# Emptying a DRAM row table in 4 KB pieces instead of 44 KB pieces

## The chip, the cores and the metric

The kernel runs on one core of a Trainium2 chip. The metric is the device time in microseconds (us) of one launch. Beside the times stands one execution that was profiled.

## The reference

A post-LayerNorm decoder layer on x of 16 batches of 100 tokens of width 256, in float32:

```python
x = layernorm(x + self_attention(x))            # 16 heads of 16, rotary
x = layernorm(x + cross_attention(x, ctx_1024)) # 16 heads of 64, causal and length mask
x = layernorm(x + moe(x))                       # 14 experts, each token goes to its best one

# moe, for a token row h:
logits = h @ router_w
e = argmax(logits); weight = softmax(logits)[e]
out = (gelu(h @ w1[e] + b1[e]) @ w2[e] + b2[e]) * weight
```

## The kernel before

The 1600 tokens are worked on in 13 tiles of 125 rows (the last has 100). One plan, a list of 1727 steps written out by hand (`STEPS`), gives the order of work; every engine walks through it in order and does the steps that are its own, with semaphores between the engines. The first part of the kernel is both attentions, the router and the placing of rows; the second part (`experts_block`) runs the experts over blocks of 128 rows.

Between the two lies a table in DRAM, `rows` ("expert_rows", line 408): 15 regions (14 experts and a spare) of CAP = 1664 rows, each row 258 words of 4 B (1032 B): the token's 256 values, its weight and its token number. POOL scatters each tile's rows into it with an indirect DMA at a computed place (step `scatter`, line 1019). The places that no token takes must hold a row whose token number is out of range, so that the later store of results drops it. So the whole table is filled with such empty rows before any scatter: 13 copies from the constant `c_empty` (lines 401 to 403), one for each block of 128 rows in all 15 regions at once. The function `empty(j)` (line 1034) issues copy j from ACT's DMA queue; it is called in ACT's step `o_hi`, after the self-attention's output of batch j + 2 has been copied out of PSUM (line 1130), for batches 2 to 14. Nothing else is issued on ACT's DMA queue but four small loads at the very start. Two copies share a semaphore, `emptied[j // 2]`.

Who waits for these copies: only `scatter` on POOL. Scatter n waits for the copies that cover the first 125 n + 125 rows of a region, in pairs:

```python
for j in range((TT * n + size(n) - 1) // P // 2 + 1):
    wait(emptied[j], 16 * min(2, CAP // P - 2 * j))
```

so scatter 0 waits for copies 0 and 1, and scatter 12, the last, for all.

What else moves at the same time: SP's queue issues the loads of x tiles (`load_x`, line 816, one tile of `xs` per step), of context tiles (`load_c`, line 829, into `cs`), and the moves of V (`move`, line 836): V is projected into `v_tile` (two column halves, copied out of PSUM by ACT, line 1084, or DVE, line 1269) and then moved from the tiles' rows to the batches' rows in `vX`, SBUF to SBUF. The next V tile may be copied into `v_tile` only when the moves of the tile before have landed (`ready_to_take`, kind "V"), and the cross-attention's product `pv.x` (line 1687) waits for the moves of its batch. The Q projection is at line 1515. Weights are loaded at line 813 at the start; the b2 vectors of the experts are broadcast to all partitions at lines 915 and 917.

Of the kernel before, what the change touches and what calls it, by code (L numbers as in the profile page):

```python
# [16 lines left out]
B, T, D = 16, 100, 256  # L17
# [5 lines left out]
NE, F = 14, 512  # L23
P = 128
# [16 lines left out]
OUT_OF_RANGE = 4096  # L41
CAP = P * ((B * T - 1) // P + 1)
ROW = D + 2
# [2 lines left out]
INSERTED = 2  # L46
LR = 4
INSERT_FROM = 10
OB = 2
KB = 2  # L50
KM = 512 // (KB * T)
# [211 lines left out]
def size(t):  # L263

    return min(TT, B * T - TT * t)
# [109 lines left out]
def post_ln_decoder(nc, x, ctx, lens, qkv_w, qkv_b, out_w, out_b, WQ, bQ, WK, bK, WV, bV, WO, bO,  # L375
# [13 lines left out]
    def const(name, a):  # L389
        return nc.inline_tensor(np.ascontiguousarray(a, np.float32), name=name).ap()  # L390
# [7 lines left out]
    c_less = const("c_less", np.tile(np.arange(NE) - P, (TT, 1)))  # L398
    c_experts_before = const("c_experts_before", np.tile(np.triu(np.ones((NE, NE)), 1).T.reshape(1, -1), (P, 1)))
    c_token = nc.inline_tensor(np.ascontiguousarray(np.arange(TT)[:, None] + TT * np.arange(NT)[None, :], np.int32), name="c_token").ap()  # L400
    empty_row = np.zeros((P, ROW), np.float32)
    empty_row[:, D + 1:] = np.full((P, 1), OUT_OF_RANGE, np.int32).view(np.float32)
    c_empty = const("c_empty", empty_row)
    c_filled = const("c_filled", np.tile(P * (1 + np.arange(MORE))[None, :], (P, 1)))

# [2 lines left out]
    rows = nc.dram_tensor("expert_rows", [(NE + 1) * CAP, ROW], F32, kind="Internal").ap()  # L408
# [8 lines left out]
    with top:  # L417
        def sem(name):
            return top.enter_context(nc.semaphore(name))
# [75 lines left out]
        with att:  # L495
# [100 lines left out]
            emptied = [sem(f"emptied{j}") for j in range((CAP // P + 1) // 2)]  # L596
# [88 lines left out]
            def hot_of(t, e):  # L685


                k = INSERTED * (t - INSERT_FROM) + e
                return (qk, rot)[k // UH][0:size(t), k % UH * P:(k % UH + 1) * P]
# [115 lines left out]
            def _(sp):  # L805
# [96 lines left out]
                for k in range(Y2S):  # L902
                    wait(scattered[k], 16 * len(range(k, INSERT_FROM, Y2S)))
                wait(*ln_done.at(("ln", "s", NT - 1)))
# [15 lines left out]
            def _(pool):  # L920
# [40 lines left out]
                def do(step):  # L961
# [47 lines left out]
                    elif kind == "scatter":  # L1009
# [5 lines left out]
                        wait(*ln_done.at(("ln", "x", n)))  # L1015
                        if n >= INSERT_FROM:

# [8 lines left out]
            def _(act):  # L1026
# [5 lines left out]
                act.dma_start(qkv_bias[0:1, :], qkv_b.rearrange("(o n) -> o n", o=1)).then_inc(bias_in, 16)  # L1032
                act.dma_start(out_bias[0:1, :], out_b.rearrange("(o n) -> o n", o=1)).then_inc(bias_in, 16)
                def empty(j):
                    chunk = rows.rearrange("(e j r) w -> e j (r w)", e=NE + 1, r=P)[:, j, :]
                    act.dma_start(chunk, c_empty.rearrange("(o r) w -> o (r w)", o=1).broadcast_to([NE + 1, P * ROW])).then_inc(emptied[j // 2], 16)

                def do(step):
                    kind, n = step[0], step[-1]
# [75 lines left out]
                    elif kind == "o_hi":  # L1115
# [13 lines left out]
                        if side == "s" and c == 1 and 2 <= b <= CAP // P + 1:  # L1129
                            empty(b - 2)  # L1130
# [21 lines left out]
            def _(dve):  # L1152
# [3 lines left out]
                def do(step):  # L1156
# [188 lines left out]
                    elif kind == "seal_out":  # L1345
# [4 lines left out]
                        wait(padded, 1)  # L1350
                        so = so_far[0:1, 2 * (INSERT_FROM // 2 % 2), 0:SEALED]
                        took.mark(dve.scalar_tensor_tensor(out=so, in0=pad[:, :], scalar=0.0, in1=so, op0=ALU.max, op1=ALU.add), step)
# [32 lines left out]
                    elif kind == "count":  # L1385
# [5 lines left out]
                        if n:  # L1391
                            wait(*counted.at(("count", n - 1)))
                            wait(*projected.at(("rank", n - 1)))
                        if n == INSERT_FROM // 2:
                            wait(*took.at(("seal_out", 0)))
# [25 lines left out]
            def _(pe):  # L1421
# [12 lines left out]
                def do(step):  # L1434
# [90 lines left out]
                    elif kind == "seal":  # L1525


                        wait(route_set, 3)
                        wait(*counted.at(("count", INSERT_FROM // 2 - 1)))
                        i = pe.matmul(ps[:, 0:NE], ones_b[:, :], so_far[:, 2 * (INSERT_FROM // 2 % 2), :], start=True, stop=True)  # L1530
# [170 lines left out]
def experts_block(nc, top, sem, sb, bank, ident, iota, half_power, rows, ones_b, chosen_sum, experts_before, filled_c,  # L1701
# [3 lines left out]
    FT = F // P  # L1705
    ALWAYS = NE + OB
    NBLK = NE + MORE
    LATER = range(ALWAYS, NBLK, OB)
    READY = SEALED + INSERTED
# [74 lines left out]
    def in_use(engine, first):  # L1784
        return engine.value_load(used_i[0:1, first - NE:first - NE + 1]) > 0
# [4 lines left out]
    def _(sp):  # L1790
# [10 lines left out]
        def load_more(n):  # L1801
            i = n - NE
            e = sp.value_load(expert_i[0:1, i:i + 1], min_val=0, max_val=NE - 1)
            at = sp.value_load(home_i[0:1, i:i + 1], min_val=0, max_val=(NE + 1) * (CAP // P) - 1)
            if i >= AHEAD:

                sp.wait_ge(*(x_of(n - AHEAD)[1:]))
                sp.wait_ge(*(w_of(n - AHEAD)[0][1:]))

            sp.wait_ge(res_ready, i + 1)  # L1810
            sp.wait_ge(out_stored[i % SLOTS_R], 16 * (i // SLOTS_R + 1))
            sp.dma_start(xin[:, i, :], blocks_of_rows[bass.ds(at, 1)].rearrange("o r w -> r (o w)")).then_inc(x_more_in[n % AHEAD], 16)

            sp.wait_ge(fc2_ready, i + 1)
            sp.dma_start(w1s[i][:, :, :], w1[bass.ds(e, 1)].rearrange("o (c p) f -> p (o c) f", p=P)).then_inc(w_more_in[n % AHEAD], 16)
            sp.dma_start(w2s[i][:, :, :], w2[bass.ds(e, 1)].rearrange("o (c p) d -> p (o c) d", p=P)).then_inc(w_more_in[n % AHEAD], 16)
# [3 lines left out]
        for first in LATER:  # L1820
            with sp.If(in_use(sp, first)):
                for n in range(first, first + OB):
                    load_more(n)

    @block.tensor
    def _(pe):
        pe.matmul(count_bank[:, 0:NE], ones_b[:, :], chosen_sum, start=True, stop=True).then_inc(counts_ready, 1)

        def turn_x(n):
            x, s, count = x_of(n)  # L1830
            pe.wait_ge(s, count)
            for c in range(KC):
                i = pe.transpose(xT_bank[n % 2][:, c * P:(c + 1) * P], x[:, c * P:(c + 1) * P], ident[:, :])
            i.then_inc(xT_ready, 1)
# [21 lines left out]
        def run(blocks, after):  # L1856

            for n in blocks:
                fc1(n)
                for k in after(n):  # L1860
                    turn_x(k)
                if n > blocks[0]:
                    fc2(n - 1)
            fc2(blocks[-1])
# [3 lines left out]
        for first in LATER:  # L1868
            with pe.If(in_use(pe, first)):
                for n in range(first, first + OB):  # L1870
                    turn_x(n)
                run(list(range(first, first + OB)), lambda n: ())

    @block.scalar
    def _(act):

        def take_x(n):
            if n < READY:

                act.copy(xTs[:, n % SLOTS_X, 0, :], xT_bank[n - SEALED][:, 0:P])  # L1880
                act.copy(xTs[:, n % SLOTS_X, 1, :], h_bank[n - SEALED][:, 0:P]).then_inc(xT_taken, 1)  # L1881
                return
            act.wait_ge(xT_ready, n + 1 - READY)
            act.copy(xTs[:, n % SLOTS_X, :, :].rearrange("p c t -> p (c t)"), xT_bank[n % 2][:, 0:D]).then_inc(xT_taken, 1)
# [23 lines left out]
        for first in LATER:  # L1908
            with act.If(in_use(act, first)):
                for n in range(first, first + OB):  # L1910
                    take_x(n)
# [132 lines left out]
```

## Time and profile before

| | us |
|---|---|
| median of 3 runs | 490.98 |
| lowest, highest | 490.39, 491.58 |
| the profiled execution, its own time | 492.36 |
| its span | 490.6 |
| TensorE (PE) busy | 455.9 |
| VectorE (DVE) busy | 344.0 |
| ScalarE (ACT) busy | 309.1 |
| GpSimd (POOL) busy | 217.6 |

In the rows below PE is the matmul side of TensorE and PEld its weight loads, SP the engine that only issues DMAs; "ACTq", "SPq" and "PEq" are the sequencers of ACT, SP and PE. L1036 is line 1036 of the kernel. "out<-in" names the tiles that an instruction writes and reads, and xN is a count. An idle time is put down to what ended it; "issue" is time in which an engine waited for nothing that the profile shows. A DMA has two times: how long its issue took on the engine that issued it, and how long after the issue it had landed. Queue q10 is ACT's, q1 SP's, q0 POOL's.

### The profile page before, as it was taken

The page shows a single profiled execution, that of the slowest core. Times are in us where ns is not written, and L with a number is a line of the kernel's source. Part 1 is how long each engine was busy: PE and PEld are TensorE (multiplying, and loading weights), DVE is VectorE, ACT ScalarE, POOL GpSimd, SP SyncE. Part 2 cuts the span into 40 slices and gives each one's busy share as a digit, 9 for nine tenths or more (in the row PEclk, how much of TensorE's full clock was granted, in tenths as well). Part 3 has the DMA queues.
Part 4 walks back from the last instruction along what each step waited for, and adds up shares of the span by engine and source line. Part 5 has one row for each costly group of instructions (what it writes and reads, how often), then busy time and mean ns, then how long its engine had stood idle before and what let it go on. Part 6 is the DMA issues. An engine that isn't in the chain of part 4 may idle for free.

```text
span 490.6 us, 12729 instructions
## 1 busy us (share of the span) xinstructions
PE 455.9 (93%) x4467; PEld 394.1 (80%) x4467; DVE 344.0 (70%) x967; ACT 309.1 (63%) x1407; POOL 217.6 (44%) x300
## 2 busy tenths in 40 slices
PE   4768899999999999999999999999999999899991
PEld 2657688887878888888878988888889888799980
DVE  2796968966797776994688597686475565666553
ACT  3447866887679867787387866686762864433430
POOL 1256844354334542742364426656132444254442
PEclk9988999999999999999999999999999999999996
DMA  5771253461141404635243214241012793799910
GB/s 169 179 177 35 67 190 127 184 218 49 68 165 28 175 24 140 229 74 172 89 152 133 74 34 178 74 158 48 31 40 79 238 373 109 210 378 372 360 37 18
DMA packets 43548, 69.32 MB, mean 141 GB/s; under 512 B 12289, under 2 KB 33782, under 8 KB 42765
## 3 DMA queue, kind: packets, MB, share of 16 engines
q1 hardware_dynamic: 40084, 39.30, 26.0%
q10 hardware_dynamic: 930, 25.83, 14.6%
q0 software_dynamic: 2464, 3.31, 2.2%
q8 instruction: 38, 0.62, 0.5%
q14 instruction: 32, 0.26, 0.2%
HBM read 58.57 MB, written 29.77 MB: 180 GB/s over the span
## 4 chain that ended last, share of the span: by engine, by line
PE 75%; DVE 8%; DMA 5%; issue 4%; POOL 3%; ACT 3%; SPq 0%; POOLq 0%; ACTq 0%; DVEq 0%
PE bank L1430 25%; PE bank L1658 8%; PE bank L1515 8%; PE bank L1853 5%; PE bank L1842 5%; PE bank L1647 5%; PE bank L1687 5%; PE bank L1474 2%; PE bank L1679 2%; PE bank L1624 2%; PE bank L1642 2%; DMA expert_rows<-y,place_i 1%; ACT probs L1105 1%; DMA vX<-v_tile 1%; DVE rot L1210 1%
## 5 line engine op out<-in xcount | busy, mean ns | idle before, releaser
L997 POOL TENSOR_TENSOR probs<-probs,row_inv 100x400 f32<-100x400 f32 x128 | 114.3, 908 | 156.2 <-DVE row_inv L1247 156.1
L1105 ACT ACTIVATE probs<-bank,neg_max 100x100 f32<-100x100 f32 x512 | 169.7, 368 | 20.3 <-DVE neg_max L1242 16.8
L1105 ACT ACTIVATION_READ_ACCUMULATOR probs<-bank,neg_max 100x1 f32 x512 | 117.8, 230 | 0.0
L1242 DVE TENSOR_REDUCE neg_max<-bank 100x4 f32<-100x400 f32 x128 | 68.8, 561 | 15.6 <-PE bank L1624 9.7
L1658 PE MATMUL bank<-ident,probs 100*100 100x100 f32 x512 | 67.0, 253 | 1.1 <-POOL probs L997 0.7
L1658 PEld LDWEIGHTS bank<-ident,probs 100*100 100x100 f32 x512 | 50.7, 129 | 11.4 <-issue 2.9
L1114 ACT COPY probsT<-bank 100x400 f32<-100x400 f32 x62 | 31.0, 501 | 34.3 <-PE bank L1658 32.4
L1515 PE MATMUL bank<-yT,W_Q 128*128 128x250 f32 (+1 forms) x224 | 49.4, 363 | 0.2 <-ACT v_tile L1084 0.2
L1254 DVE COPY probsT<-bank 100x400 f32<-100x400 f32 x66 | 37.4, 567 | 15.0 <-PE bank L1658 13.8
L1430 PE MATMUL bank<-cT_h,W_K 128*128 128x250 f32 (+1 forms) x224 | 44.6, 286 | 0.6 <-DVE cT_l L1178 0.6
L1515 PEld LDWEIGHTS bank<-yT,W_Q 128*128 128x128 f32 x224 | 38.8, 190 | 4.6 <-ACT v_tile L1084 0.5
L1430 PE MATMUL bank<-W_O,oX_h 128*125 128x256 f32 (+1 forms) x224 | 41.2, 284 | 0.0
L1894 ACT ACTIVATE hT<-bank,b1c 128x128 f32<-128x128 f32 x64 | 18.3, 368 | 34.0 <-PE bank L1842 34.0
L1430 PE MATMUL bank<-W_V,cT_h 128*125 128x512 f32 (+1 forms) x104 | 36.3, 432 | 1.0 <-DVE v_tile L1269 0.9
L1430 PEld LDWEIGHTS bank<-cT_h,W_K 128*128 128x128 f32 x224 | 36.0, 190 | 1.0 <-DVE W_K L1161 0.9
L1430 PE MATMUL bank<-W_self,xT_h 128*100 128x256 f32 (+2 forms) x116 | 31.3, 357 | 4.0 <-DVE kX L1168 3.9
L1430 PEld LDWEIGHTS bank<-W_O,oX_h 128*125 128x125 f32 (+1 forms) x224 | 33.8, 184 | 0.2
L1842 PEld LDWEIGHTS bank<-xTs,w 128*128 128x128 f32 x256 | 30.6, 192 | 1.6 <-issue 1.0
L1842 PE MATMUL bank<-xTs,w 128*128 128x128 f32 x256 | 31.0, 275 | 0.7 <-ACT xTs L1881 0.4
L1430 PE MATMUL bank<-W_O,oX_l 128*125 128x256 f32 (+1 forms) x112 | 31.4, 280 | 0.0
L1430 PE MATMUL bank<-cT_l,W_K 128*128 128x250 f32 (+1 forms) x112 | 31.2, 278 | 0.0
L1647 PE MATMUL bank<-kX,qX 64*100 64x100 f32 x512 | 30.4, 258 | 0.0
(195 smaller groups left out, 965.1 us busy)
## 6 DMA issues: line engine op xcount, KB each, us to landing
expert_rows<-c_empty ACTq DMA_DIRECT2D x13, 1935.0 KB, 8.9
w<-in_L_ffn_w_dram SPq DMA_DIRECT2D x36, 512.0 KB, 9.7
vX<-v_tile SPq DMA_DIRECT2D x14, 200.0 KB
vX<-v_tile SPq DMA_DIRECT2D x12, 150.0 KB
xs<-in_x_dram SPq DMA_DIRECT2D x12, 125.0 KB
vX<-v_tile SPq DMA_DIRECT2D x12, 100.0 KB
kX<-in_L_xattn_WK_dram SPq DMA_DIRECT2D x2, 512.0 KB, 5.8
qX<-in_L_xattn_WV_dram SPq DMA_DIRECT2D x2, 512.0 KB, 6.2
```

The costliest lines, as they stand in the source:

```text
L997: probs_ready.mark(pool.tensor_tensor(v, v, r, ALU.mult), step)
L1105: i = act.activation(probs[:, k % SLOTS, w], sc_bank[p % 2 * 2 + u][0:T, w], ACT.Exp, bias=neg_max[:, k % SLOTS, h:h + 1], accum_out=row_s ...
L1114: copied[kind].mark(act.copy(probsT[:, k % SLOTS, :], pt_bank[0:T, 0:UW]), step)
L1242: max_ready.mark(dve.tensor_reduce(neg_max[:, k % SLOTS, :], src, AX_X, ALU.max, negate=True), step)
L1254: copied[kind].mark(dve.tensor_copy(probsT[:, k % SLOTS, :], pt_bank[0:T, 0:UW]), step)
L1430: i = pe.matmul(ps, lefts[a][k], rights[b][k], start=(k == 0 and q == 0), stop=(k == n - 1 and q == 2))
L1515: i = pe.matmul(ps[:, h * w:(h + 1) * w], W_Q[:, c, m * P:(m + 1) * P], yT[:, c, 0:w], start=(c == 0), stop=(c == KC - 1))
L1647: i = pe.matmul(two[u][0:T, h * T:(h + 1) * T], qX[r, c * UH + h, t], kX[r, c * UH + h, t], start=False, stop=(h == UH - 1), skip_group_ch ...
L1658: i = pe.transpose(pt_bank[0:T, h * T:(h + 1) * T], probs[:, k % SLOTS, h * T:(h + 1) * T], ident[0:T, 0:T])
L1687: i = pe.matmul(pv_bank[r:r + DK, col:col + T], vX[:, b % 2, head * DK:(head + 1) * DK], probsT[:, k[c][u], h * T:(h + 1) * T], start=True ...
L1842: i = pe.matmul(h_bank[n % 2][:, f * P:(f + 1) * P], w[:, c, f * P:(f + 1) * P], xTs[:, n % SLOTS_X, c, :], start=(c == 0), stop=(c == KC ...
L1853: i = pe.matmul(y_bank[n % 2][:, 0:D], hT[:, n % SLOTS_X, f, :], w[:, f, :], start=(f == 0), stop=(f == FT - 1))
```

## The change

The source of the copies, `c_empty`, becomes four empty rows (4128 B) instead of 128, and each copy of 15 regions of 128 rows is written as 15 x 32 blocks of four rows, every block read from the same four rows. The bytes written, the number of copies, their queue, their place in the order and their semaphores stay as they are.

```diff
+EMPTY_ROWS = 4
...
-    empty_row = np.zeros((P, ROW), np.float32)
-    empty_row[:, D + 1:] = np.full((P, 1), OUT_OF_RANGE, np.int32).view(np.float32)
+    empty_row = np.zeros((EMPTY_ROWS, ROW), np.float32)
+    empty_row[:, D + 1:] = np.full((EMPTY_ROWS, 1), OUT_OF_RANGE, np.int32).view(np.float32)
     c_empty = const("c_empty", empty_row)
...
                 def empty(j):
-                    chunk = rows.rearrange("(e j r) w -> e j (r w)", e=NE + 1, r=P)[:, j, :]
-                    act.dma_start(chunk, c_empty.rearrange("(o r) w -> o (r w)", o=1).broadcast_to([NE + 1, P * ROW])).then_inc(emptied[j // 2], 16)
+                    chunk = rows.rearrange("(e j k r) w -> e j k (r w)", e=NE + 1, k=P // EMPTY_ROWS, r=EMPTY_ROWS)[:, j, :, :]
+                    act.dma_start(chunk, c_empty.rearrange("(o k r) w -> o k (r w)", o=1, k=1).broadcast_to([NE + 1, P // EMPTY_ROWS, EMPTY_ROWS * ROW])).then_inc(emptied[j // 2], 16)
```

A region's 128 rows are 132,096 B in one piece in the table; the old copies moved them as three pieces of 44,032 B.

## Rows read from the trace of the kernel before

**Rows 1.** The page: the span, and busy us, share and instructions by engine.
```profile
span 490.6 us, 12729 instructions
PE 455.9 (93%) x4467; PEld 394.1 (80%) x4467; DVE 344.0 (70%) x967; ACT 309.1 (63%) x1407; POOL 217.6 (44%) x300
```

**Rows 2.** The page: the chain that ended last, by engine and by line.
```profile
PE 75%; DVE 8%; DMA 5%; issue 4%; POOL 3%; ACT 3%; SPq 0%; POOLq 0%; ACTq 0%; DVEq 0%
PE bank L1430 25%; PE bank L1658 8%; PE bank L1515 8%; PE bank L1853 5%; PE bank L1842 5%; PE bank L1647 5%; PE bank L1687 5%; PE bank L1474 2%; PE bank L1679 2%; PE bank L1624 2%; PE bank L1642 2%; DMA expert_rows<-y,place_i 1%; ACT probs L1105 1%; DMA vX<-v_tile 1%; DVE rot L1210 1%
```

**Rows 3.** Line 1036, the copies: issue ns min/median/max, first and last start; landing.
```profile
L1036 ACTq DMA_DIRECT2D expert_rows<-c_empty x13: 852/861/965, 67.6 to 316.9; - x13
...
DMA to landing us min/median/max: 8.2/8.9/10.5
```

**Rows 4.** Stretch 67:330: its us; busy PE, PEld, DVE, ACT, POOL; clock; DMA; GB/s.
```profile
67.00:330.00 263.00, 259.79 (x2790) 223.33 (x2778) 203.67 (x557) 195.29 (x953) 121.18 (x153) 1.00 0.37 126
```

**Rows 5.** Waits of 67 to 330 us: us in total, times, longest.
```profile
PE bank L1602 <- DVE so_far L1398: 1.1, 2, 0.8
...
PE bank L1430 <- DVE oS_l L1260: 0.2, 1, 0.2
...
ACT v_tile L1084 <- DMA vX<-v_tile: 1.5, 1, 1.5
...
ACT v_tile L1084 <- issue: 0.6, 1, 0.6
ACT probs L1105 <- issue: 0.4, 1, 0.4
...
POOL y L1008 <- DMA expert_rows<-y,place_i: 0.3, 1, 0.3
```

**Rows 6.** DMA of 67 to 330 us: ACT's queue, packets, MB, share of 16 engines.
```profile
q10 hardware_dynamic: 780, 25.76, 27.2%
```

**Rows 7.** DMA of 408 to 412.5 us, the last b2 broadcast alone: the same columns.
```profile
q1 hardware_dynamic: 144, 0.79, 43.5%
```

**Rows 8.** DMA of 338 to 344 us: POOL's queue, scatters, the same columns.
```profile
q0 software_dynamic: 225, 0.25, 15.6%
```

**Rows 9.** Line 1019, the scatters: all thirteen, then the one at 163.7 us.
```profile
L1019 POOL DMA_INDIRECT expert_rows<-y,place_i x13: 992/1280/1415, 163.7 to 416.7; - x13
...
DMA to landing us min/median/max: 2.7/4.6/11.1
...
DMA to landing us min/median/max: 10.7/10.7/10.7
```

**Rows 10.** Timeline of ACT's queue: three of the thirteen issues, start us and us.
```profile
81.61 0.86 ACTq L1036 DMA_DIRECT2D expert_rows<-c_empty  x1
...
191.29 0.86 ACTq L1036 DMA_DIRECT2D expert_rows<-c_empty  x1
...
201.16 0.86 ACTq L1036 DMA_DIRECT2D expert_rows<-c_empty  x1
```

**Rows 11.** Issues of loads on SP: ns min/median/max, first and last start us.
```profile
L813 SPq DMA_DIRECT2D kX<-in_L_xattn_WK_dram x2: 413/498/582, 8.2 to 8.7; - x2
L813 SPq DMA_DIRECT2D qX<-in_L_xattn_WV_dram x2: 1018/1526/2035, 13.3 to 14.4; - x2
L813 SPq DMA_DIRECT2D W_Q<-in_L_xattn_WQ_dram x2: 383/1886/3389, 24.1 to 24.5; - x2
...
L816 SPq DMA_DIRECT2D xs<-in_x_dram x13: 258/263/392, 0.7 to 252.0; - x13
```

**Rows 12.** Chain at 107.6 us, and timeline behind it (idle before and its releaser).
```profile
107.59 6.21 DMA vX<-v_tile
...
113.88 0.59 ACT L1084 COPY v_tile<-bank 125x512 f32<-125x512 f32 x1 [1.48 <-DMA vX<-v_tile]
...
114.52 0.48 PE L1515 MATMUL bank<-yT,W_Q 128*128 128x250 f32 x1 [0.24 <-ACT v_tile L1084]
```

## The prediction

> **What bounds the kernel now.** I read the page's busy shares first. TensorE is busy 455.9 of 490.6 us and every other engine has at least 30% of the span free [rows 1]. The reader is to see that only a change which makes TensorE wait less, or more, can move the time. The chain that ended last says the same by line: 75% of it is TensorE, 5% is DMA, and none of its named pieces is the emptying of the row table [rows 2].
>
> Then the stretches. The thirteen emptying copies are issued between 67.6 and 316.9 us [rows 3], so the stretch that matters is 67 to 330 us. In it TensorE is busy 259.79 of 263 us at a granted clock of 1.00, the 2.4 GHz level [rows 4]. The difference, 3.2 us or 0.65% of the span, is all that any change to the copies can give back there. ACT is busy 195.29 us of the same stretch (74%), DVE 203.67 us (77%).
>
> Third, the waits of that stretch: what ended them. Of the engines' waits only two are put down to a transfer: ACT's copy into v_tile waited once, 1.5 us, for a move of V rows, and POOL waited 0.3 us for a scatter [rows 5]. TensorE's own, six lines from 1.1 down to 0.2 us, name VectorE and ScalarE, never a transfer [rows 5].
>
> **What the change does, part by part.**
>
> *The transfer itself.* Each copy writes 15 regions (14 experts and one spare) of 128 rows of 1032 B, 1,981,440 B. Before, a region is three pieces of 44,032 B; after, 32 pieces of 4,128 B, so 480 pieces instead of 45. Nothing is removed from the program: 13 issues stay 13 issues on the same queue at the same places, with the same semaphores. The price now: in the stretch the queue of these copies moved 25.76 MB in 27.2% of 16 engines' time [rows 6]. 0.272 x 16 x 263 = 1145 us, so 22.5 KB/us per engine and 88 us of engine time per copy; 780 packets [rows 6] are 60 per copy, the 45 pieces and 15 small ones, as if 15 engines closed their part, one per region; shared by 15 engines it is 5.9 us, inside a median landing of 8.9 us after the issue [rows 3].
>
> No row shows a copy of this shape, so its cost is bounded from both sides. The nearest favourable row is the broadcast of b2: 768 KB, every one of 128 partitions reading the same 6 KB, 43.5% of 16 engines over 4.5 us [rows 7], which is 31.3 us for 0.79 MB, 25 KB/us per engine. It also bears on the new source: all 480 pieces read the same 4 KB, and here many reads of one 6 KB place were no slower than the copies are now. At that rate a copy needs 79 us of engine time, 5.2 us on 15 engines, and lands after 8.9 - 0.6 = 8.3 us. The unfavourable row is the scatter, which also writes rows of the table: 0.25 MB in 15.6% of 16 engines over 6 us [rows 8], 16.7 KB/us; at that rate a copy takes 7.9 us and lands after 10.9 us. I take 8.3 us, because the broadcast is like the new copy in piece size and in re-reading its source, and the scatter's share holds its small packets too. Either value costs nothing on the path: the first scatter starts at 163.7 us [rows 9] and waits only for the first two copies, issued at 67.6 and 81.6 us [rows 3, 10]; the last scatter starts at 416.7 us [rows 9] and waits for the copy of 316.9 us. The cover is over 70 us each time.
>
> The Trainium skill speaks against the change here: Perfetto Trace Analysis, section DMA Optimizations, says that larger transfers use HBM better and counts batching up to 4 or 8 KB as the gain. By it the 44 KB pieces should be at least as good as 4 KB ones; the broadcast's 25 KB/us against 22.5 does not bear that out here, and neither value reaches the time.
>
> *The issues on ACT.* They take 852 to 965 ns, median 861 [rows 3], while ACT's own work goes on: the idle time of ACT that no release explains is only 0.6 + 0.4 = 1.0 us in the stretch [rows 5]. Whether 480 pieces take longer to issue than 45 the trace of this queue does not show. SP's weight loads bound it: a 512 KB load in 1024 runs of 512 B took 413 ns, one in 2048 runs of 256 B took 383 ns, but the second of each of three pairs, issued right behind the first, took 582, 2035 and 3389 ns [rows 11]. The count alone does not lengthen an issue; a full queue does. The copies are alone on their queue, the nearest pair is 9.9 us apart by their issues (191.29 and 201.16 us) [rows 10] and 8.3 us is enough to drain one. So I take 861 ns again, a cost of nothing. Below: an issue as short as a load of x, 263 ns [rows 11], could return at most the 1.0 us of ACT's idle time. Above: 1018 ns, the slower first load [rows 11], adds 0.16 x 13 = 2.0 us of ACT time, 1.5 us of it on the path if it passes in ACT's share of 74%.
>
> *The transfers beside the copies.* A 44 KB piece holds an engine 44.0/22.5 = 2.0 us, a 4.1 KB one 0.16 us at the new rate. Small transfers caught between them are late now: the scatter at 163.7 us landed after 10.7 us, where the median of all thirteen is 4.6 [rows 9], and the move issued at 107.6 us, 4 us behind a copy, stands on the chain with 6.21 us [rows 12]. That move is the 1.5 us of ACT: its copy into v_tile began late, and behind it TensorE's Q product lost 0.24 us [rows 12]. If the shorter pieces let that move through 2 us or more sooner, ACT no longer waits and TensorE gains 0.24 us; what is late next there is TensorE's own order of work. The other late transfers are waited for by nobody but POOL's 0.3 us, so they give nothing.
>
> The Trainium skill has a rule against even this: DMA: Bandwidth & Descriptors, section Queues, rings and completion order, says that an engine takes turns between queues only after a whole packet, of typically 9 to 17 descriptors. By it several 4 KB pieces could still be drained in one turn and the move would stay late; the sum would then be 0 instead of -0.24 us.
>
> **The sum.** 0 for the copies, 0 for the issues, -0.24 us for the late move. Against the profiled execution, 492.36 us (span 490.6 and 1.8 us around it), that is 492.1. That execution was 1.4 us above the median of the runs, 490.98; carried over to it the forecast is 490.7 us, no change that can be measured. About 0.2%, 1.0 us, is what a measurement of this kernel can tell from no change.
>
> **The rivals.**
> 1. *Faster: the short pieces free more than the one stall.* All transfers caught beside copies come earlier, and with them V rows, residuals and context tiles; small gaps of TensorE that the waits put down to engines would close because those engines were held by a transfer further back. For it: there are several such transfers, landing up to 11.1 us after the issue [rows 9]. Against it: nearly nobody waits for them [rows 5]. Price: half of the 3.2 us gap, 490.98 - 1.6 = 489.4 us. Its ceiling is 487.8.
> 2. *Slower: the issue grows on ACT.* If generating 480 pieces holds ACT's queue as the second weight load held SP's, each issue takes, say, the median of W_Q's two, 1886 ns [rows 11]: 1.0 us more, 13.3 us of ACT time, 74% of it on the path: 491.0 + 9.9 = 500.9. It decides from 0.11 us per issue: 0.11 x 13 x 0.74 = 1.0 us. For it: ACT feeds TensorE with every exp, and an issue beyond about 0.9 us is no longer hidden. Against it: 1024 and 2048 runs issued in 0.4 us on an empty queue.
> 3. *Slower: one 4 KB source is a slow source.* If 15 engines reading the same 4 KB were held to half the rate, a copy would land after 8.9 + 5.9 = 14.8 us; the moves that run into copies would meet twice as many. Each further us at the one place where a move is waited for costs nearly a us: up to 6 us, 497. Against it: the broadcast of b2.
> 4. *The change does not do what it says:* pieces are joined again on their way, or turns are taken in groups. Then nothing moves: 491.0, inside the forecast.
>
> **How the numbers follow.** Forecast with rival 4: 0.69, its own range 490.0 to 491.9 us. Rival 1: 0.17, around 489.4. Rival 2: 0.10, from 492 upward, mostly by a small growth of the issue. Rival 3: 0.04. So faster 0.17, same 0.69, slower 0.14. The range reaches down to rival 1's middle, 489.3, and up past the 1.5 us bound of the slower issue, 490.7 + 1.5 = 492.2, to 492.6; under a tenth is left out on either side.
>
> **What would show it.** Right: 13 issues of about 0.86 us; a landing near 8.3 us; 13 x (480 + 15) = 6435 packets on that queue in the stretch where there were 780; TensorE again near 260 busy in 263 us; the 1.5 us wait of ACT gone and the scatters' longest landing well below 11.1 us. Wrong: issues over 1 us with new "issue" idle time ahead of ACT's exp (rival 2); landings of 12 us and more (rival 3); TensorE's gap between 67 and 330 us under 2 us (rival 1); the landings of moves and scatters unchanged (rival 4).

## The result, and the profile after

| | before | after |
|---|---|---|
| median of 8 runs each, us | 491.28 | 496.92 |
| lowest to highest, us | 490.24 to 493.22 | 494.48 to 497.98 |
| ratio of after to before, 95% interval | | 1.0100 (1.0072 to 1.0128) |
| the profiled execution, its own time, us | 492.36 | 495.7 |
| its span, us | 490.6 | 493.9 |

The changed kernel is 1% slower, where no measurable change was forecast. The two traces differ by 3.3 us of span, the medians by 5.6 us; experiment 10 comes back to that gap. Everything below line 48 stands one line further down: the copies are L1037, the copy into v_tile is ACT L1085, the Q product is PE L1516.

The page of after: span, busy time of the engines, the chain by engine and by line (they answer to [rows 1, 2]).

```profile
span 493.9 us, 12729 instructions
...
PE 457.7 (93%) x4467; PEld 395.0 (80%) x4467; DVE 344.5 (70%) x967; ACT 309.0 (63%) x1407; POOL 217.7 (44%) x300
...
PE 70%; DVE 9%; DMA 7%; issue 5%; POOL 4%; ACT 2%; SPq 0%; POOLq 0%; ACTq 0%; DVEq 0%
PE bank L1431 22%; PE bank L1516 8%; PE bank L1659 7%; PE bank L1854 5%; PE bank L1843 5%; PE bank L1688 5%; PE bank L1648 5%; DMA vX<-v_tile 4%; PE bank L1475 2%; PE bank L1680 2%; POOL probs L998 2%; PE bank L1625 2%; PE bank L1643 1%; DMA expert_rows<-y,place_i 1%; ACT probs L1106 1%
```

The busy times hardly move: no engine has more work. In the chain, DMA went from 5% to 7% and "DMA vX<-v_tile", the move of V rows, from 1% to 4%. The emptying copies themselves still do not appear in it.

The copies of after by line: issue ns min/median/max, first and last start, landing ([rows 3]).

```profile
L1037 ACTq DMA_DIRECT2D expert_rows<-c_empty x13: 852/861/966, 67.3 to 320.4; - x13
...
DMA to landing us min/median/max: 11.3/12.0/14.0
```

The DMA view of after, 67 to 330 us: ACT's queue, packets, MB, share of 16 engines ([rows 6]).

```profile
q10 hardware_dynamic: 6340, 25.43, 35.9%
```

The issue is as it was, and the pieces are really 4 KB ones: 6340 packets where there were 780 (the last copy ends at 334.4 us, outside the stretch). But they are slower: 0.359 x 16 x 263 = 1511 us of engine time for 25.43 MB is 16.8 KB/us per engine, against 22.5, and a copy lands after 12.0 us instead of 8.9.

Where TensorE lost its time shows when the span is cut into stretches: first the kernel before, then after (columns as in [rows 4]: stretch, its length, busy PE, PEld, DVE, ACT, POOL, clock, DMA, GB/s).

```profile
67.00:114.00 47.00, 46.44 (x523) 39.36 (x512) 37.06 (x96) 36.32 (x185) 21.35 (x27) 1.00 0.52 184
114.00:120.00 6.00, 5.76 (x46) 4.65 (x45) 5.41 (x13) 4.64 (x21) 2.66 (x5) 1.00 0.22 62
120.00:330.00 210.00, 207.58 (x2226) 179.33 (x2223) 161.20 (x450) 154.34 (x748) 97.17 (x124) 1.00 0.35 115
```

```profile
67.00:114.00 47.00, 46.42 (x508) 39.10 (x500) 37.39 (x97) 35.90 (x182) 21.62 (x28) 1.00 0.64 182
114.00:120.00 6.00, 3.68 (x16) 2.85 (x18) 2.79 (x7) 3.98 (x19) 0.73 (x1) 0.72 0.13 40
120.00:330.00 210.00, 207.39 (x2223) 179.34 (x2219) 161.09 (x449) 152.05 (x734) 96.59 (x121) 1.00 0.41 113
...
116.00:119.40 3.40, 3.08 (x8) 2.52 (x8) 2.20 (x5) 3.20 (x17) 0.00 (x0) 0.51 0.11 30
```

Only one of the three stretches differs: six microseconds from 114 to 120, in which TensorE is busy 3.68 instead of 5.76 us, at a granted clock of 0.72 instead of 1.00. Thirteen slow copies, and the loss of this trace stands nearly all at one place.

That place in the chain of after, and in the timelines of ACT and TensorE (start us, us; in brackets the idle time and what ended it; [rows 12] is the same place before).

```profile
107.29 8.32 DMA vX<-v_tile
```

```profile
115.68 0.59 ACT L1085 COPY v_tile<-bank 125x512 f32<-125x512 f32 x1 [3.58 <-DMA vX<-v_tile]
...
116.32 3.43 PE L1516 MATMUL bank<-yT,W_Q 128*128 128x250 f32 x8 [2.34 <-ACT v_tile L1085]
```

A copy is issued at 103.1 us and lands after 12.3 us, at 115.4; before it was issued at 103.4 and landed after 10.2, at 113.6. The move behind it takes 8.32 us instead of 6.21 and lands at 115.61 instead of 113.80, each time 0.2 us after the copy. The move did not get in between the short pieces. Its queue is SP's, q1, and in the queues of 107.3 to 113.0 us it has no packet at all:

```profile
q10 hardware_dynamic: 297, 1.21, 65.6%
q8 instruction: 1, 0.02, 1.0%
```

So for 5.7 us 297 packets of the copy were started and none of the move. In experiment 3, where no copy stands ahead, 19 packets of the same move had started 1.6 us after its issue.

From 115.4 us every step hands the 2.1 us on undiminished: ACT's wait goes from 1.48 to 3.58 us, TensorE's from 0.24 to 2.34 us, because the next Q product needs the PSUM bank that ACT's copy into v_tile frees. Then comes a second loss: the eight Q products take 3.43 us instead of 1.96, as the granted clock in 116.0 to 119.4 us is 0.51, the 1.2 GHz level, where before it stayed at 1.00. So the first P.V product after them starts at 119.68 us where it started at 116.41, 3.3 us late, and the two spans differ by 3.3 us. (2.1 and 1.5 are 3.6; the changed kernel had come to this place 0.3 us earlier, as the start of its first copy shows, 67.3 against 67.6 us.)

### The profile page after: what moved, and what is told of

The parts are those of the page before. It is cut to its first block, busy times and chain, and to the rows that moved or that the text cites. A ratio compares the mean times of both kernels' runs of the same rounds, so it can differ in the third digit from the quotient of the medians.

```text
span 493.9 us, 12729 instructions
## 1 busy us (share of the span) xinstructions
PE 457.7 (93%) x4467; PEld 395.0 (80%) x4467; DVE 344.5 (70%) x967; ACT 309.0 (63%) x1407; POOL 217.7 (44%) x300
## 4 chain that ended last, share of the span: by engine, by line
PE 70%; DVE 9%; DMA 7%; issue 5%; POOL 4%; ACT 2%; SPq 0%; POOLq 0%; ACTq 0%; DVEq 0%
PE bank L1431 22%; PE bank L1516 8%; PE bank L1659 7%; PE bank L1854 5%; PE bank L1843 5%; PE bank L1688 5%; PE bank L1648 5%; DMA vX<-v_tile 4%; PE bank L1475 2%; PE bank L1680 2%; POOL probs L998 2%; PE bank L1625 2%; PE bank L1643 1%; DMA expert_rows<-y,place_i 1%; ACT probs L1106 1%
## 5 line engine op out<-in xcount | busy, mean ns | idle before, releaser
L1516 PE MATMUL bank<-yT,W_Q 128*128 128x250 f32 (+1 forms) x224 | 50.8, 371 | 2.3 <-ACT v_tile L1085 2.3
L1255 DVE COPY probsT<-bank 100x400 f32<-100x400 f32 x66 | 37.5, 568 | 16.1 <-PE bank L1659 14.9
L1516 PEld LDWEIGHTS bank<-yT,W_Q 128*128 128x128 f32 x224 | 39.8, 195 | 7.0 <-ACT v_tile L1085 2.6
L1431 PE MATMUL bank<-W_self,xT_h 128*100 128x256 f32 (+2 forms) x116 | 32.9, 373 | 4.0 <-DVE kX L1169 3.9
L1431 PE MATMUL bank<-W_V,cT_h 128*125 128x512 f32 (+1 forms) x104 | 34.8, 416 | 0.8 <-DVE v_tile L1270 0.5
```

The source lines that it names most:

```text
L1255: copied[kind].mark(dve.tensor_copy(probsT[:, k % SLOTS, :], pt_bank[0:T, 0:UW]), step)
L1431: i = pe.matmul(ps, lefts[a][k], rights[b][k], start=(k == 0 and q == 0), stop=(k == n - 1 and q == 2))
L1516: i = pe.matmul(ps[:, h * w:(h + 1) * w], W_Q[:, c, m * P:(m + 1) * P], yT[:, c, 0:w], start=(c == 0), stop=(c == KC - 1))
```

## The experiments

All kernels compute the whole result. Diffs are against the changed kernel unless said otherwise; times stand beside the kernel before on the same chip, and of a long line only the part that changes is shown. The ratio with its interval is not made from the two medians and can differ a little from their quotient. Two questions had to be settled. Why is the copy slower: because its pieces are short (theory P), or because all pieces read one 4 KB place (theory S)? And is the one late move, with the half clock behind it, the whole loss (theory A), or do slow copies also cost elsewhere (theory B)? The expectations of 3 and 4 call A theory C and B theory W.

**1. Same writes, a source of 128 rows.** Block k of a region reads rows 4k to 4k + 3 of a 128-row source.

```diff
-    empty_row = np.zeros((EMPTY_ROWS, ROW), np.float32)
+    empty_row = np.zeros((P, ROW), np.float32)
...
-c_empty.rearrange("(o k r) w -> o k (r w)", o=1, k=1)
+c_empty.rearrange("(o k r) w -> o k (r w)", o=1, k=P // EMPTY_ROWS)
```

> Pieces of 4,128 B as in the changed kernel, but read from a source of 128 rows again (32 different places of 4 KB), so only the source differs from the changed kernel. Theory S (one 4 KB source, read by all engines at once, is a slow source): the copies' landing falls from 12.0 us back to 8.3 to 9.0 us, the queue's share in the stretch 67 to 330 us from 36% to 25 to 27%, and the time to 490.5 to 491.5 us. Theory P (a short piece costs more per byte, wherever it is read from): landing stays at 11.5 to 12.5 us and the time at 495 to 498 us.

Measured: 491.12 us against 490.70, ratio 0.9995 (0.9976 to 1.0013). But the trace says that this was no test. The copies of this kernel (landing) and its ACT queue, 67 to 330 us:

```profile
DMA to landing us min/median/max: 8.1/8.5/10.5
```

```profile
q10 hardware_dynamic: 780, 25.76, 27.1%
```

780 packets, as in the kernel before: blocks that adjoin in source and target are joined again into pieces of 44 KB. It is the old kernel in another notation, and tells P and S apart in nothing. That was rival 4 of the prediction, for this edit.

**2. Blocks of 32 rows (33 KB), one 33 KB source.** `EMPTY_ROWS = 32`.

> EMPTY_ROWS = 32: pieces of 33 KB, all 60 of a copy read from the same 33 KB. Theory P: nearly the old pieces, so landing near 8.9 us and 490.5 to 491.5 us. Theory S: the source is shared by all engines as in the changed kernel, though eight times longer; if sharing itself is what costs, landing is 11 to 12 us and the time 494 to 498 us; if only a source as short as 4 KB costs, this run cannot tell the two theories apart.

Measured: 491.43 us, 1.0010 (0.9992 to 1.0027); landing 9.6 us, ACT's wait 1.93 us, TensorE's 0.69. Pieces nearly as long as the old ones, from a source a quarter as big as the old: hardly a difference. Again both theories can live with it.

**3 and 4. No copy ahead of the late move.** The copy that was issued after batch 5's output, 4 us ahead of the move, is left out there, and the copies from it on come one batch later; in 3 on the changed kernel, in 4 on the kernel before.

```diff
-                        if side == "s" and c == 1 and 2 <= b <= CAP // P + 1:
-                            empty(b - 2)
+                        if side == "s" and c == 1 and 2 <= b <= CAP // P + 2 and b != 5:
+                            empty(b - 2 if b < 5 else b - 3)
```

> The changed kernel, but no copy is issued in ACT's step of batch 5 (at 103 us); the copies from the fourth on move one batch later, and the last is issued at batch 15. Theory C (the whole loss is the one move of V rows at 107 us that lands behind the copy of 103 us, with the slow clock that follows TensorE's wait): TensorE's 2.3 us wait and the half clock after it are gone, time 490.0 to 491.3 us, ratio to before 0.998 to 1.001. Theory W (thirteen slower copies cost a little everywhere): the loss shrinks by no more than a third, 494 to 496 us.

> The kernel before with the same shift of the copies. Theory C: the small wait of that place (0.24 us of TensorE) goes, 490.5 to 491.3 us, ratio 0.998 to 1.000, so the long pieces too wait at that place and only there. Theory W: no change at all, ratio 1.000.

Measured: 3 took 491.75 us against 490.70, 1.0028 (1.0009 to 1.0047), with copies as slow as ever (landing 12.1 us); that is above the 1.001 of C and far below the 494 us of W. 4 took 491.07 us, 1.0003 (0.9988 to 1.0017). The timelines of 3 at the place:

```profile
111.36 0.58 ACT L1085 COPY v_tile<-bank 125x512 f32<-125x512 f32 x1
...
113.19 1.86 PE L1516 MATMUL bank<-yT,W_Q 128*128 128x250 f32 x8
```

Neither engine waits, the clock of 114 to 120 us is 1.00, and about three quarters of the loss is gone with the slow copies still there: theory A for most of it. And 4 shows that there was nothing measurable to win: the 1.48 us of ACT and 0.24 us of TensorE before, taken away whole, bring no time outside an interval of 0.6 us less to 0.8 us more.

**5. 4 KB pieces from 32 places.** The source has 32 blocks of five rows, of which four are read; the gaps keep the pieces apart.

```diff
-    empty_row = np.zeros((EMPTY_ROWS, ROW), np.float32)
+    empty_row = np.zeros((P // EMPTY_ROWS * (EMPTY_ROWS + 1), ROW), np.float32)
...
-c_empty.rearrange("(o k r) w -> o k (r w)", o=1, k=1)
+c_empty.rearrange("(o k r) w -> o k (r w)", o=1, r=EMPTY_ROWS + 1)[:, :, 0:EMPTY_ROWS * ROW]
```

> Pieces of 4,128 B, each of a region's 32 pieces from a place of its own: the source is 32 blocks of five rows, of which four are read, so that the pieces cannot be joined into longer ones as they were with 128 adjoining rows. Packets on the queue must be 6435 in the stretch. Theory S (one 4 KB source is slow): landing 8.3 to 9.5 us, time 490.5 to 491.5 us. Theory P (the short piece itself costs): landing 11.5 to 12.5 us, time 495 to 498 us.

Measured: 492.04 us against 490.91, 1.0012 (0.9989 to 1.0036). Landing, ACT's queue in 67 to 330 us, and ACT at the place:

```profile
DMA to landing us min/median/max: 8.2/9.2/12.0
```

```profile
q10 hardware_dynamic: 6435, 25.76, 27.6%
```

```profile
111.41 0.59 ACT L1085 COPY v_tile<-bank 125x512 f32<-125x512 f32 x1 [0.92 <-DMA vX<-v_tile]
```

This is the test that 1 was meant to be. The pieces are 4 KB (6435 packets, 13 x 495), and the rate is 25.76 MB in 0.276 x 16 x 263 = 1161 us, 22.2 KB/us, practically that of the 44 KB pieces. Theory P falls; S stands. It also answers the hope behind the change: that copy was issued at 101.5 us and landed after 9.5, at 111.0, and ACT went on at 111.41, so the move still came in at the copy's end, pieces of 4 KB or not.

**6. Sixteen engines.** Blocks outside, regions inside, so that the slowest dimension is 32 and not 15.

```diff
-"(e j k r) w -> e j k (r w)", e=NE + 1, k=P // EMPTY_ROWS, r=EMPTY_ROWS)[:, j, :, :]
+"(e j k r) w -> k e j (r w)", e=NE + 1, k=P // EMPTY_ROWS, r=EMPTY_ROWS)[:, :, j, :]
...
-.broadcast_to([NE + 1, P // EMPTY_ROWS, EMPTY_ROWS * ROW])
+.broadcast_to([P // EMPTY_ROWS, NE + 1, EMPTY_ROWS * ROW])
```

> The changed kernel with the 32 blocks as the outer index and the 15 regions as the inner one; the same 480 pieces from the same 4 KB, in another order and perhaps on 16 engines (496 packets per copy) instead of 15. Theory P: landing times 15/16, 11.0 to 11.8 us, time 494 to 498 us. Theory S: one more reader of the same place does not help, 12 us or more, 495 to 499 us. If the order in which the regions are written matters, landing changes by more than 1 us either way.

Measured: 495.02 us against 490.91, 1.0068 (1.0035 to 1.0101). The copies by line, and ACT's queue in 67 to 330 us:

```profile
L1037 ACTq DMA_DIRECT2D expert_rows<-c_empty x13: 557/575/667, 69.0 to 321.3; - x13
...
DMA to landing us min/median/max: 11.1/11.6/13.5
```

```profile
q10 hardware_dynamic: 6309, 25.25, 40.2%
```

One engine more does not raise the rate: 0.402 x 16 x 263 = 1692 us for 25.25 MB is 14.9 KB/us per engine, times 16 engines 239 KB/us in all, where the changed kernel has 16.8 x 15 = 252. With 5 beside it, the engines share a limit, that of the place they read. The issue, though, fell from 861 to 575 ns. By the landing alone S missed: 11.6 us lies where P had put it, but of the 0.4 us gained the issue is 0.29. The order of the writes changed along with the number of engines.

**7. Blocks of 16 rows (16.5 KB), one source.** `EMPTY_ROWS = 16`.

> EMPTY_ROWS = 16: pieces of 16.5 KB, all 120 from the same 16.5 KB. Theory P with a fixed price per piece, from 8.9 us with 3 pieces per region and 12.0 with 32: 0.11 us per piece, so 8 pieces land after 9.4 us and the time is 491 to 492 us. Theory S: between 9.6 (33 KB source) and 12.0 us (4 KB source) by how much shorter the source is, 10 to 11 us, 492 to 494 us.

Measured: 492.02 us, 1.0012 (0.9989 to 1.0034); landing 9.8 us, 26.9% of 16 engines for 25.76 MB (22.8 KB/us), ACT's wait 1.82 us, TensorE's 0.58. The landing lies between the 9.4 us of P and the 10 to 11 of S. At 16.5 KB one shared place no longer holds the engines back.

**8. Blocks of one row (1 KB), one source.** `EMPTY_ROWS = 1`.

> EMPTY_ROWS = 1: pieces of 1 KB, 128 per region, all from the same 1 KB. Theory P: 0.11 us per piece, 12.0 + 96 x 0.11 = 22 us landing; Theory S: at least 15 us. In either case the copies overlap each other more and the time is 500 us or more, if other queues still wait behind them; if engines change queues after some pieces, the moves' landing stays near 8 us although the copy takes twice as long, and the time stays at 495 to 498 us.

Measured: 661.22 us, 1.3424 (1.3348 to 1.3499); the profiled execution took 669.35 us. Its copies by line, ACT's queue in 67 to 330 us, and waits of that stretch (us in total, times, longest):

```profile
L1037 ACTq DMA_DIRECT2D expert_rows<-c_empty x13: 853/961/24165, 67.5 to 469.1; - x13
...
DMA to landing us min/median/max: 36.1/60.6/91.2
```

```profile
q10 hardware_dynamic: 14306, 14.65, 60.3%
```

```profile
ACT qX L1094 <- issue: 23.4, 1, 23.4
...
DVE v_tile L1270 <- DMA vX<-v_tile: 14.8, 1, 14.8
...
PE bank L1475 <- DMA xs<-in_x_dram: 13.0, 1, 13.0
...
PE bank L1688 <- DMA vX<-v_tile: 7.1, 1, 7.1
```

14.65 MB in 0.603 x 16 x 263 = 2537 us is 5.8 KB/us per engine, 87 in all. Neither expectation foresaw landings of 60.6 us. The copies overlap each other, an issue is held for 24 us with ACT behind it, and moves and loads come late. Piece and place shrink together here, so 87 is not the place's limit alone.

**9. A place of its own for each region.** 15 places of 4 KB, each read 32 times, by the engine of its region.

```diff
-    empty_row = np.zeros((EMPTY_ROWS, ROW), np.float32)
+    empty_row = np.zeros(((NE + 1) * (EMPTY_ROWS + 1), ROW), np.float32)
...
-c_empty.rearrange("(o k r) w -> o k (r w)", o=1, k=1)
+c_empty.rearrange("(e k r) w -> e k (r w)", k=1, r=EMPTY_ROWS + 1)[:, :, 0:EMPTY_ROWS * ROW]
```

> The changed kernel's 15 x 32 pieces of 4,128 B, but region e reads its 32 pieces from a 4,128 B place of its own: 15 places, each read 32 times by whichever engine serves that region, where the changed kernel has one place for all and the kernel of 32 places landed after a median of 9.2 us. It tells two readings of the slow source apart. Reading R, a place is slow because the same 4 KB is read again and again (32 times by one engine in a row): landing near the changed kernel's 12.0 us, ACT's copy into v_tile at about 111 to 116 us waits 3 to 3.6 us, TensorE's Q product behind it waits about 2.3 us, time near 496.9 us (1.0%% slower). Reading T, a place is slow because fifteen engines read it at one time: landing near 9.2 us, ACT's wait near 1 us, no wait of TensorE there, time within 0.2%% of the kernel before. In both, 6435 packets on the queue between 67 and 330 us and issues of about 0.86 us.

Measured: 491.79 us against 491.96, 1.0002 (0.9972 to 1.0032). Landing, and ACT's queue in 67 to 330 us:

```profile
DMA to landing us min/median/max: 9.0/9.6/12.0
```

```profile
q10 hardware_dynamic: 6433, 25.76, 28.5%
```

1199 us of engine time, 21.5 KB/us. An engine that reads the same 4 KB 32 times is hardly slowed, 21.5 against 22.5; fifteen engines reading one 4 KB at one time is what is slow. Reading T, not R. ACT's wait was 1.92 us, though, and TensorE's 0.68, where T expected 1 us and none: the copy ahead of the move landed after 10.5 us here.

**10 and 11. The changed kernel again, and experiment 3's kernel again.**

> The changed kernel as it stands, in more rounds, beside the same kernel with the shifted order of copies. The medians so far say 5.6 us slower (ratio 1.0072 to 1.0128), the two profiled traces 3.3 us (2.1 us of waiting and about 1.2 us of the eight Q products at half clock). If all of the loss is the one late move and what follows it, the ratio comes out near 1.007 and the trace shows the same place: ACT's wait about 3.6 us, TensorE's about 2.3 us, the eight Q products about 3.4 us. If there is a further loss that the traces do not show, the ratio stays near 1.010 or above.

> The changed kernel with the shifted copies (no copy ahead of the late move) once more, in more rounds. If the late move and its half clock are the whole loss, the ratio is 1.000 to 1.001. If slow copies cost something elsewhere as well, it is near 1.003 again, as measured the first time (1.0009 to 1.0047), with no wait of TensorE for the move at about 112 us in the trace.

Measured: 10 took 497.76 us against 491.05, 1.0105 (1.0059 to 1.0151); 11 took 491.66 us, 1.0010 (0.9990 to 1.0030). The ratio of 10 is the one that its expectation gave to a further loss. Its copies by line, and the place in its chain and its timelines:

```profile
L1037 ACTq DMA_DIRECT2D expert_rows<-c_empty x13: 852/861/960, 66.4 to 320.7; - x13
```

```profile
106.39 9.37 DMA vX<-v_tile
```

```profile
115.84 0.58 ACT L1085 COPY v_tile<-bank 125x512 f32<-125x512 f32 x1 [4.64 <-DMA vX<-v_tile]
...
116.48 3.38 PE L1516 MATMUL bank<-yT,W_Q 128*128 128x250 f32 x8 [3.40 <-ACT v_tile L1085]
```

The same place a microsecond worse: the copy ahead landed after 13.4 us and TensorE stood for 3.40 us. The spans, 493.9 and 495.5 us, are only 3.3 and 4.9 us above the kernel before, but they hold a start that differs between executions whatever the copies are: the first copy goes out at 67.6 us before, 67.3 after, 66.4 in 10, 65.5 in 1 and 69.0 in 4 (granted clock of the first 67 us in 1 and 4: 0.97 and 0.92). From the first copy to the end the kernel before takes 490.6 - 67.6 = 423.0 us, the changed one 426.6 and 429.1, so 3.6 and 6.1 us more, while 1 to 5, 7, 9 and 11 take 422.2 to 423.8. The two ratios, 1.0100 and 1.0105 of some 491 us, are 4.9 and 5.2 us. What 11 has left is not to be told from nothing, so the shift removes nine tenths of the loss by the medians of 10 and 11, with an interval that reaches from about 0.7 to all of it, and about three quarters by experiment 3.

In both traces of the changed kernel a second, small place appears that the first reading had passed over, VectorE's copy into v_tile at about 335 us (after, then 10):

```profile
334.67 0.69 DVE L1270 COPY v_tile<-bank 125x512 f32<-125x512 f32 x1 [0.79 <-DMA vX<-v_tile]
```

```profile
335.59 0.69 DVE L1270 COPY v_tile<-bank 125x512 f32<-125x512 f32 x1 [1.45 <-DMA vX<-v_tile]
```

It waits for a move behind the copy of 320 us: 0.8 to 1.4 us in each of the five executions in which all engines read one 4 KB place and a copy goes out there (the changed kernel twice, 3, 6, 11), and not at all in the kernel before, 1, 2, 4, 5, 7 and 9. TensorE lost 0.7 us by it in 10. And the shift makes a place of its own: the copy that now goes out last, at 338.4 us in 3 and 337.5 in 11, has a move behind it, for which ACT waited 1.49 us in 3 and, in 11, this long:

```profile
351.95 0.59 ACT L1085 COPY v_tile<-bank 125x512 f32<-125x512 f32 x1 [2.07 <-DMA vX<-v_tile]
```

In 4, with the old pieces, it did not wait there.

**12. Both places cleared.** Copies after batches 1 to 4, 6 to 13 and 15.

```diff
-                        if side == "s" and c == 1 and 2 <= b <= CAP // P + 1:
-                            empty(b - 2)
+                        if side == "s" and c == 1 and 1 <= b <= CAP // P + 2 and b not in (5, 14):
+                            empty(b - 1 if b < 5 else b - 2 if b < 14 else b - 3)
```

> The changed kernel with its slow copies, but the batches after which a copy is issued are 1 to 4, 6 to 13 and 15: none ahead of the move at about 107 us (batch 5) and none ahead of the one at about 325 us (batch 14). In the four executions seen with slow copies in those places, VectorE's copy into v_tile at about 330 us waited 0.8 to 1.4 us for a move; in none of the seven others did it wait. If these two late moves are all that the slow copies cost, no wait for a V move is left between 67 and 345 us, and the ratio is 0.999 to 1.001. If slow copies also cost something that no wait names, the ratio stays at 1.001 to 1.003 as with the shift of the first place alone. The landing of the copies stays near 12 us in both.

Measured: 493.90 us against 491.12, 1.0048 (1.0028 to 1.0068): worse than 11, and neither expectation held. Both v_tile waits are gone, but the one at 356 us is there (1.58 us), the first copy now goes out at 57.5 us, and TensorE's timeline shows a new wait:

```profile
71.17 0.40 PE L1475 MATMUL bank<-ident,xs 125*128 125x125 f32 x2 [1.37 <-DMA xs<-in_x_dram]
```

A load of x, issued at 66.5 us, had come behind that copy, which landed at 70.6. A copy as fast as the old ones, 8.2 to 10.5 us, would have landed by 65.7 to 68.0; the old pieces in this order were not run. Theory A, taken as "these two moves and nothing else", falls with it: in each place seen, a slow copy cost where it stood ahead of a transfer that somebody waited for. No version beat the kernel before.

## Why the prediction was wrong

*What bounds the kernel.* TensorE does, as read, and the 3.2 us of idle time were rightly the ceiling of a gain. They say nothing of what a loss can cost.

*The transfer: the step that failed first.* I chose between two rows, 25 KB/us by the broadcast of b2 [rows 7] and 16.7 KB/us by the scatter [rows 8], and took the first, for a landing of 8.3 us. Measured: 16.8 KB/us and 12.0 us. The unfavourable row gave the rate almost exactly, by accident, as the scatter does not read one small place, and even so its landing, 10.9 us, was 1.1 us short. What I compared in the broadcast was its re-reading, not its demand on the place: 31.3 us of engine time in 4.5 us is 7 engines at once on the mean, 175 KB/us from its 6 KB, while the new copy's 15 engines at the old rate would ask 22.5 x 15 = 337 KB/us of its 4 KB and got 252. Experiment 9 shows that re-reading by itself was not the question.

*"Either value costs nothing on the path": the step that turned the miss into a loss.* I followed the copy's landing to those who wait for it, the scatters, over 70 us later; that cover held. But a transfer also costs those queued behind it, and the prediction itself had the row: a move 4 us behind a copy, with ACT and TensorE waiting for it [rows 12]. Rival 3 priced just that ("each further us at the one place where a move is waited for costs nearly a us"), and the sum left it out.

*The late move: wrong in sign.* Shorter pieces were to let the move through, for -0.24 us. They do not: for 5.7 us no packet of it started. With a copy ahead of the move, the move lands at that copy's end, whatever the pieces:

| kernel | piece, source | copy landed at | move landed at | ACT waited | TensorE waited | 8 Q products |
|---|---|---|---|---|---|---|
| before | 44 KB, 132 KB | 113.6 | 113.80 | 1.48 | 0.24 | 1.96 |
| 2 | 33 KB, 33 KB | 113.5 | 113.72 | 1.93 | 0.69 | 1.96 |
| 7 | 16.5 KB, 16.5 KB | 113.7 | 114.04 | 1.82 | 0.58 | 1.96 |
| 9 | 4 KB, 15 places | 115.3 | 115.62 | 1.92 | 0.68 | 1.96 |
| 6 | 4 KB, one, 16 engines | 116.5 | 116.79 | 3.17 | 1.93 | 2.70 |
| after | 4 KB, one | 115.4 | 115.61 | 3.58 | 2.34 | 3.43 |
| 10 | 4 KB, one | 115.6 | 115.76 | 4.64 | 3.40 | 3.38 |

(us; the first column of times is the start of the issue plus its landing, the second the chain's start of the move plus its length.) The Trainium skill's rule against the gain, DMA: Bandwidth & Descriptors, section Queues, rings and completion order, that an engine changes queues only after a whole packet, pointed the right way. The move lagged 0.2 to 0.4 us behind the copy's end in all seven; where the turns between the queues lie, no run shows. The scatters' longest landing, too, stayed at 11.1 us. And experiment 4 shows that even a full success would have brought nothing to measure.

*The issues.* Right: 852/861/966 ns with 480 pieces, as with 45, and no new idle time on ACT. Rival 2 did not happen. Its mechanism appeared only in experiment 8, where earlier copies were still under way.

*Larger transfers.* The Trainium skill's rule in Perfetto Trace Analysis, section DMA Optimizations, which I set aside, had the sign right: these small pieces were worse. But experiment 5 shows that it is not their size: at 4 KB from 32 places the rate is 22.2 KB/us against 22.5 at 44 KB.

*The rivals and the chances.* What happened is rival 3, at 0.04: it named the slow source, the place and up to 497 us, with a landing of 14.8 where 12.0 was measured. That its time fits so well is partly chance: the landing at the place grew by 2.1 us and not by 6, and a term that it lacked, the half clock after TensorE's wait, 3.43 - 1.96 = 1.5 us, made up a part. One row, of a transfer with half the engines at work, was no ground for 0.04. The range ended at 492.6 us because the sum held "nothing" for the landing. The unfavourable bound carried to the move, 10.9 - 8.9 = 2.0 us later at nearly a us each, and the half clock, for which it had no row, would have given 491.0 + 2.0 + 1.5 = 494.5 us as its upper end, still 2.4 us under the measured median.

*What stays open.* The losses of the two traces from the first copy on, 3.6 and 6.1 us, lie on both sides of the 4.9 and 5.2 us of the ratios. The medians, 5.6 and 6.7 us apart, say more; with starts that scatter by up to 3.5 us between traces, that rest is not settled. Why the copy ahead of the move landed after 12.3 us in one trace and 13.4 in the other is open as well.

## What to carry to other kernels

When a transfer may get slower, do not only look for who waits for it: list what is issued behind it on any queue while it runs, and who waits for that; here thirteen copies with 70 us of cover lost the time mostly at one move of V rows, and moving them opened other places. A constant that all DMA engines read at once should not be a few KB at one place: 16 KB or more, or a place for each engine, was nearly as good as the old 132 KB (9.8 and 9.6 us against 8.9). And a row that is to price a new transfer must match it in engines at work at once, not only in piece size.

## What the runs showed of the hardware

- One 4 KB place in DRAM, read by all engines at once, gave 252 KB/us to 15 engines and 239 to 16; 15 places of 4 KB gave 21.5 x 15 = 323, 32 places 333, one place of 16.5 KB 342. The Trainium skill, DMA: Bandwidth & Descriptors, section Latency and other measured facts, tells of a relative of this, copies at row pitches of some MiB that run at half rate, and infers that streams in lock step meet on one HBM channel. No run here has such a pitch, and none shows what inside the memory sets the limit here, or whether another 4 KB place would do better.
- Blocks written as 4 KB that adjoin on both sides were moved as 44 KB again (experiment 1): the notation does not fix the piece, a gap in the source does.
- With 15 as the slowest dimension a copy made 495 packets and an issue took 861 ns; with 32 there were (6598 - 150)/13 = 496 packets, 480 pieces and 16 small ones, and the issue took 575 ns. The Trainium skill, in the same page's section Why a DMA increments its semaphore by 16 and not by 1, gives the number of engines as the largest divisor of that dimension up to 16; 15 and 16 small packets agree. The issue of 575 ns was new to me.
- When TensorE had stood for 2.34 us, its granted clock was 0.51 in 116.0 to 119.4 us, and after 3.40 us of standing the same eight products took the same 3.4 us; with waits of 0.69 us (experiment 2) and 1.37 us (12) it stayed at 1.00. In experiment 6 it stood for 1.93 us until 117.5, ran at 1.00 until about 118.5 and then at 0.51 until 122:

```profile
116.00:118.50 2.50, 1.00 (x5) 0.91 (x6) 0.62 (x2) 1.63 (x6) 0.33 (x1) 1.00 0.03 11
118.50:122.00 3.50, 3.50 (x23) 2.47 (x22) 3.05 (x8) 2.34 (x14) 0.64 (x1) 0.51 0.11 29
122.00:126.00 4.00, 4.00 (x41) 3.23 (x39) 1.26 (x2) 1.96 (x8) 2.41 (x4) 1.00 0.15 46
```

So the wait of 2.34 us cost another 1.5 us, and that of 3.40 us another 1.4.
